# Layer 3 in another order: TensorE takes the next q product and the projection ahead of attention, VectorE the output ahead of the cap

## The chip, the core and the metric

The kernel runs on one core of one Trainium2 chip. The metric is the device time of one execution in microseconds (us). PE is TensorE, ACT is ScalarE, DVE is VectorE, POOL is GpSimd and SP is the queue of SyncE, which here only starts the stores. Each engine takes its own instructions in the order in which they stand, and they meet through semaphores: a wait holds the instruction that it stands at, and all that stand behind it on that engine.

## The reference

Four layers work on x, of shape 16 x 96 x 16 x 16 in float32. Each adds to x what it makes of the group norm of x: window attention, shifted window attention, a quantized depthwise and pointwise convolution, and a spiking linear attention. Only the last, layer 3, is touched:

```python
x = x + _L3_conv_ref(_gn(x), ...)          # _gn: 32 groups of 3 channels, per sample

def spike(x): return jnp.round(jnp.clip(x, 0.0, 4.0)) / 4.0
xs = spike(x)
q = spike(conv_bn(xs, q_w, ...)); k = spike(conv_bn(xs, k_w, ...)); v = spike(conv_bn(xs, v_w, ...))
kv   = jnp.einsum('bhnd,bhne->bhde', k, v)            # 8 heads of 12, 256 tokens
attn = jnp.einsum('bhnd,bhde->bhne', q, kv) * (scale * 2)
out  = conv_bn(spike(attn), p_w, ...)
```

`conv_bn` is a 1 x 1 convolution over the 96 channels with a scale and a shift for each.

## The kernel before

Channels lie on partitions and tokens on the free axis. Layer 3 works on pairs of samples (8 pairs, `PAIRS`), so that most instructions are 96 x 512. It is a software pipeline: `L3_STEPS` counts i from -3 to 8, and a step i works on several pairs at once. For pair j, the stages are:

- ACT norm (`act_l3_norm`, L1331, two instructions), then DVE cap at 4 (`dve_l3_spike`, L1338): the first spike. In step i it is done for pair i+3.
- PE q, k and v products (`pe_l3_qkv`, L1346, three matmuls each, since the weights are split in three parts), in banks 2, 3 and 4; ACT counts them (`act_l3_count`, L1355) and DVE caps them (`dve_l3_clip`, L1364). In step i for pair i+2.
- PE turns k and v (`pe_l3_turn`, L1373, eight transposes, bank 5), ACT copies them out (`act_l3_turn`, L1379), PE multiplies them (`pe_l3_kv`, L1385, four matmuls, bank 6), and DVE masks and splits the product with three instructions (`dve_l3_kv`, L1392, L1396, L1398). In step i for pair i+1.
- PE attention (`pe_l3_attn`, L1407, four matmuls, bank 0), ACT count (`act_l3_attn`, L1414), DVE cap (`dve_l3_attn`, L1419). In step i for pair i.
- PE projection (`pe_l3_proj`, L1427, three matmuls, bank 1), DVE output (`dve_l3_out`, L1442), then SP stores the pair. In step i for pair i-1. POOL puts x plus a shift into the output tile ahead of it (`pool_l3_bias`, L1437), once the tile's former store has landed.

The group norm is computed for the samples 0 to 7 and 8 to 15 apart. That of the second half, for pairs 4 to 7, falls into the first steps of layer 3: DVE `dve_norm_in` (L605 to L609) in step -1, one small PE matmul (`pe_group_norm`, L635), DVE `dve_norm_out` (L616 to L618) in step 0, POOL L624 and L627, and then ACT's norm of pair 4 in step 1.

The order is written out by hand in `pe_l3`, `act_l3` and `dve_l3`. Three waits matter below. The q product of a pair waits until all three counts of the pair before are done; k and v have no wait of their own:

```python
def pe_l3_qkv(pe, j, par, i0, i1):
    if i0 == 0:
        pe.wait_ge(l3["spike"], j + 1)
        wait(pe, l3["count"], j * 3)
...
def act_l3_attn(act, j, par):
    act.wait_ge(l3["attn"], j + 1)
...
def pe_l3_attn(pe, j, par):
    pe.wait_ge(l3["kv_step"], j * 3 + 3)
```

The order of ACT, which the change leaves alone, is: count of attention (pair i), q count (i+2), copy of the turned k and v (i+1), norm (i+3), k and v counts (i+2).

Of the kernel before, what the change touches and what calls it, by code (L numbers as in the profile page):

```python
# [142 lines left out]
def build(nc, a, out):  # L143

    ctx = ExitStack()
    with ctx:
# [20 lines left out]
        def const(name, rows=128):  # L167
            lo, hi = CONSTS[name]
            return cst[0:rows, lo:hi]
# [111 lines left out]
        def wait(eng, s, v):  # L281

            if not (isinstance(v, int) and v <= 0):
                return eng.wait_ge(s, v)
# [292 lines left out]
        def gn_count(layer, half):  # L577

            return layer * 2 + half + 1
# [53 lines left out]
        def pe_group_norm(pe, layer, half):  # L633
            pe.wait_ge(gn_step, (gn_count(layer, half) - 1) * STEPS + STEPS_IN)
            nc.tensor.matmul(ps_mix[0:C, 0:2 * HB], const("group_mean", C), gn_in[:, :], start=True, stop=True).then_inc(gn_pe, 1)  # L635
# [631 lines left out]
        def dve_l2_stats(dve, j):  # L1267
            dve.wait_ge(l2_res, j + 1)
            dve_stats(dve, 3, j * 2, 2)
# [64 lines left out]
        def dve_l3_spike(dve, j, par):  # L1334

            dve.wait_ge(l3["norm"], j * 2 + 2)
            wait(dve, l3["qkv"], j * 3 - 3)
            nc.vector.tensor_scalar(spike_in[par][0:C, :], xn3[par][:, :], 4, None, ALU.min).then_inc(l3["spike"], 1)  # L1338
# [5 lines that stand above are left out]
            for i in range(i0, i1):  # L1344
                for part in range(3):
                    last = nc.tensor.matmul(ps_qkv3[i][0:C, :], w3_parts[:, part, i * C:(i + 1) * C], spike_in[par][:, :],  # L1346
                                            start=(part == 0), stop=(part == 2))
                last.then_inc(l3["qkv"], 1)
# [9 lines left out]
        def dve_l3_clip(dve, j, par, i0, i1):  # L1358

            for i in range(i0, i1):  # L1360
                dve.wait_ge(l3["count"], j * 3 + (i + 1))
                if i == 0:
                    wait(dve, l3["attn"], j - 1)
                nc.vector.tensor_scalar(qkv3[par][:, i, :], count3[par][:, i, :], 4, None, ALU.min).then_inc(l3["clipped"], 1)  # L1364
# [3 lines left out]
        def pe_l3_turn(pe, j, par):  # L1368
            pe.wait_ge(l3["clipped"], j * 3 + 3)
            wait(pe, l3["turned_sb"], j)  # L1370
            for k in range(2):
                for b in range(4):
                    last = nc.tensor.transpose(turned[:, k, b, :], qkv3[par][:, 1 + k, b * 128:(b + 1) * 128], ident_b[:, :])  # L1373
            last.then_inc(l3["turned"], 1)
# [6 lines left out]
        def pe_l3_kv(pe, j, par):  # L1381
            pe.wait_ge(l3["turned_sb"], j + 1)
            wait(pe, l3["kv_step"], j * 3)
            for b in range(4):
                last = nc.tensor.matmul(ps_kv3[0:C, b // 2 * C:(b // 2 + 1) * C], kvT[:, 0, b, :], kvT[:, 1, b, :],  # L1385
                                        start=(b % 2 == 0), stop=(b % 2 == 1))
            last.then_inc(l3["kv"], 1)
# [12 lines left out]
        def pe_l3_attn(pe, j, par):  # L1400
            pe.wait_ge(l3["kv_step"], j * 3 + 3)
            wait(pe, l3["count_a"], j)
            if j == 0:
                pe.wait_ge(l2_y, PAIRS)
            for b in range(2):
                for part in range(2):
                    last = nc.tensor.matmul(ps_attn3[0:C, b * T:(b + 1) * T], kv_parts[:, part, b, :],  # L1407
                                            qkv3[par][:, 0, b * T:(b + 1) * T], start=(part == 0), stop=(part == 1))
            last.then_inc(l3["attn"], 1)
# [6 lines left out]
        def dve_l3_attn(dve, j, par):  # L1416
            dve.wait_ge(l3["count_a"], j + 1)
            wait(dve, l3["proj"], j)
            nc.vector.tensor_scalar(spike_a[0:C, :], count_a[:, :], 4, None, ALU.min).then_inc(l3["spike_a"], 1)  # L1419

        def pe_l3_proj(pe, j, par):
            pe.wait_ge(l3["spike_a"], j + 1)
            wait(pe, l3["out"], j)
            if j == 0:
                pe.wait_ge(l2_y, PAIRS)
            for part in range(3):
                last = nc.tensor.matmul(ps_proj3[0:C, :], w3_parts[:, part, 3 * C:4 * C], spike_a[:, :],  # L1427
                                        start=(part == 0), stop=(part == 2))
            last.then_inc(l3["proj"], 1)
# [9 lines left out]
        def dve_l3_out(dve, j, par):  # L1439
            dve.wait_ge(l3["proj"], j + 1)  # L1440
            dve.wait_ge(l3["x_bias"], j + 1)
            nc.vector.scalar_tensor_tensor(y_out[par][:, :], ps_proj3[0:C, :], bn_s4[:, 3:4], y_out[par][:, :],  # L1442
                                           ALU.mult, ALU.add).then_inc(l3["out"], 1)
# [9 lines left out]
        def pair3(j):  # L1453

            return [(j, j % 2)] if 0 <= j < PAIRS else []

        def pe_l3(pe, i):
            for at in pair3(i):
                pe_l3_attn(pe, *at)
            for at in pair3(i - 1):  # L1460
                pe_l3_proj(pe, *at)
            for at in pair3(i + 2):
                pe_l3_qkv(pe, *at, 0, 1)
            for at in pair3(i + 1):
                pe_l3_turn(pe, *at)
            for at in pair3(i + 2):
                pe_l3_qkv(pe, *at, 1, 2)
            for at in pair3(i + 1):
                pe_l3_kv(pe, *at)
            for at in pair3(i + 2):  # L1470
                pe_l3_qkv(pe, *at, 2, 3)
            if i == -1:
                pe_group_norm(pe, 3, 1)

        def act_l3(act, i):
            for at in pair3(i):
# [9 lines left out]
                act_l3_count(act, *at, 1, 3)  # L1486

        def dve_l3(dve, i):
            for at in pair3(i):
                dve_l3_attn(dve, *at)  # L1490
            for at in pair3(i - 1):
                dve_l3_out(dve, *at)
            for at in pair3(i + 2):
                dve_l3_clip(dve, *at, 0, 1)
            for at in pair3(i + 1):
                dve_l3_kv(dve, *at)
            for at in pair3(i + 3):
                dve_l3_spike(dve, *at)
            for at in pair3(i + 2):
                dve_l3_clip(dve, *at, 1, 3)  # L1500
            if i == -1:
                dve_l2_stats(dve, PAIRS - 1)
                dve_norm_in(dve, 3, 1)
            if i == 0:
                dve_norm_out(dve, 3, 1)
# [80 lines left out]
```

## Time and profile before

| | us |
|---|---|
| Time, median of 3 runs (lowest, highest) | 438.77 (437.97, 439.72) |
| The profiled execution: its own time | 439.99 |
| Its span, first to last instruction | 438.1 |
| PE busy | 382.5 (87%) |
| DVE busy | 320.0 (73%) |
| ACT busy | 246.3 (56%) |
| POOL busy | 197.1 (45%) |

The span is what the trace shows; the execution's own time has 1.9 us more around it. The busy shares are means over all four layers. Layer 3 starts near 384 us and has the last eighth of the span, so that its own rows say what bounds it. Times of rows are us from the start of the span.

### The profile page before, as it was taken

What the parts mean: (1) busy time and instruction counts of PE and PEld (TensorE: products, weight loads), DVE (VectorE), ACT (ScalarE), POOL (GpSimd) and SP (SyncE); (2) the same over time, 40 slices, a digit from 0 to 9 for tenths busy, and PEclk for the clock granted to TensorE, in tenths of its full rate; (3) what the DMA queues carried; (4) which work ended last, traced back from release to release, by engine and by line L of the source; (5) the groups of instructions that cost most, each with busy time, mean ns of one, the idle gap of its engine ahead of it and who ended that gap; (6) DMA issues with size and microseconds to landing.
All of it is one profiled execution on the core that took longest, in us unless ns stands there. A gap on an engine that the chain in (4) does not pass through costs nothing.

```text
span 438.1 us, 13521 instructions
## 1 busy us (share of the span) xinstructions
PE 382.5 (87%) x4971; PEld 282.5 (64%) x4971; DVE 320.0 (73%) x730; ACT 246.3 (56%) x554; POOL 197.1 (45%) x319
## 2 busy tenths in 40 slices
PE   0178599999999999999999999999999999858773
PEld 0168377888888787777777777777777533325441
DVE  0488288777787867878777777777878679965783
ACT  0010366878778675665666666666566455457871
POOL 8202056675666754445444444444544352442341
PEclk9999999999999999999999999999999999997996
DMA  8900000000000000000000000000000000000111
GB/s 290 166 9 1 0 4 1 4 0 0 0 0 0 3 2 3 2 1 1 2 3 1 0 0 0 0 0 1 1 2 3 1 0 0 1 0 18 39 37 54
DMA packets 8520, 7.15 MB, mean 16 GB/s; under 512 B 5058, under 2 KB 8130, under 8 KB 8354
## 3 DMA queue, kind: packets, MB, share of 16 engines
q1 hardware_dynamic: 3984, 5.26, 4.1%
q10 hardware_dynamic: 4498, 1.38, 1.8%
q8 instruction: 25, 0.41, 0.4%
q14 instruction: 13, 0.11, 0.1%
HBM read 5.06 MB, written 1.57 MB: 15 GB/s over the span
## 4 chain that ended last, share of the span: by engine, by line
PE 63%; DVE 16%; issue 9%; POOL 4%; DMA 3%; ACT 3%; DVEq 0%; POOLq 0%; ACTq 0%
PE bank L726 12%; PE bank L760 12%; PE bank L789 11%; PE bank L769 9%; PE bank L736 6%; DVE conv L1238 5%; PE bank L833 4%; PE bank L818 3%; DMA table<-in_L_conv_rpb_table 3%; POOL y_out L1437 2%; PE bank L555 2%; DVE stats L584 2%; DVE row_max L961 2%; PE bank L835 1%; PE bank L1346 1%
## 5 line engine op out<-in xcount | busy, mean ns | idle before, releaser
L999 POOL TENSOR_TENSOR probs<-probs,row_max 128x384 f32<-128x384 f32 x128 | 105.5, 830 | 128.4 <-DVE row_max L961 127.7
L957 DVE TENSOR_TENSOR probs<-bank,bias 128x384 f32<-128x384 f32 x128 | 65.4, 552 | 56.6 <-PE bank L760 56.4
L860 ACT ACTIVATE probsT<-bank 128x384 f32<-128x384 f32 x128 | 61.2, 492 | 63.7 <-PE bank L769 63.7
L961 DVE TENSOR_REDUCE row_max<-probs 128x6 f32<-128x384 f32 x128 | 68.2, 545 | 1.0
L769 PE MATMUL bank<-cst,probs 128*128 128x128 f32 x384 | 62.6, 280 | 0.0
L760 PE MATMUL bank<-k,q 64*64 64x128 f32 x1536 | 58.0, 282 | 3.7 <-ACT k L907 1.9
L789 PE MATMUL bank<-v,probsT 128*64 128x18 f32 (+1 forms) x1536 | 57.7, 219 | 1.2 <-DVE headsN L986 0.8
L760 PEld LDWEIGHTS bank<-k,q 64*64 64x64 f32 x1536 | 42.4, 135 | 25.3 <-issue 24.3
L789 PEld LDWEIGHTS bank<-v,probsT 128*64 128x64 f32 x1536 | 50.1, 137 | 12.6 <-issue 11.7
L923 DVE COPY v<-bank 64x384 f32<-64x384 f32 (+1 forms) x96 | 46.8, 487 | 9.6 <-PE bank L736 7.2
L769 PEld LDWEIGHTS bank<-cst,probs 128*128 128x128 f32 x384 | 44.4, 140 | 10.9 <-issue 5.0
L726 PE MATMUL bank<-xn,w 128*128 128x256 f32 x192 | 49.6, 381 | 0.0
L907 ACT ACTIVATE k<-bank,cst 128x256 f32<-128x256 f32 x96 | 40.6, 485 | 0.0
L726 PEld LDWEIGHTS bank<-xn,w 128*128 128x128 f32 x192 | 32.7, 190 | 2.5
L1009 POOL TENSOR_TENSOR x<-y_attn,rel_bc 96x96 f32<-96x96 f32 (+3 forms) x64 | 19.3, 333 | 26.3 <-ACT y_attn L877 26.3
L1238 DVE SCALAR_TENSOR_TENSOR conv<-pad,dw_u,conv 96x512 f32<-96x512 f32 x32 | 29.9, 935 | 1.0
L624 POOL TENSOR_TENSOR gn_rstd<-gn_veps,cst 96x8 f32<-96x8 f32 x8 | 13.4, 1676 | 35.9 <-DVE gn_veps L618 35.9
L1247 PE MATMUL bank<-pad,tapT 96*96 96x512 f32 x64 | 28.9, 594 | 0.0
L894 ACT ACTIVATE q<-bank,b_q,cst 128x256 f32<-128x256 f32 x48 | 25.2, 568 | 5.5 <-PE bank L726 5.4
L865 ACT COPY heads<-bank 128x384 f32<-128x384 f32 x32 | 15.5, 486 | 22.2 <-PE bank L818 22.2
L736 PE MATMUL bank<-w,xn 128*64 128x192 f32 x256 | 26.4, 327 | 0.0
L818 PE MATMUL bank<-cst,headsN 128*128 128x128 f32 (+1 forms) x128 | 22.9, 281 | 3.4 <-DVE gn_veps L618 2.8
(137 smaller groups left out, 581.4 us busy)
## 6 DMA issues: line engine op xcount, KB each, us to landing
rel_bc<-in_L_conv_rel_index SPq DMA_DIRECT2D x1, 2048.0 KB, 8.8
x<-in_x SPq DMA_DIRECT2D x4, 384.0 KB, 12.2
out_dram<-y_out SPq DMA_DIRECT2D x8, 192.0 KB, 2.1
w<-in_L_conv_w_qkv ACTq DMA_DIRECT2D x1, 432.0 KB, 4.9
cst<-in_consts ACTq DMA_DIRECT2D x1, 421.0 KB
p<-in_L_conv_w_out ACTq DMA_DIRECT2D x1, 144.0 KB, 4.7
pos<-in_L_conv_pos_emb SPq DMA_DIRECT2D x8, 2.0 KB
b_qk<-in_L_conv_qkv_b ACTq DMA_DIRECT2D x8, 0.1 KB, 6.8
```

The source lines that it names most:

```text
L726: last = nc.tensor.matmul(o[:, half * T:(half + 1) * T], w[:, col:col + 128], xn[par][:, :], start=True, stop=True)
L736: last = nc.tensor.matmul(o[h * WT:(h + 1) * WT, at_ * n:(at_ + 1) * n], xn[par][:, w * WT:(w + 1) * WT], w_v[:, h], start=True, stop=True)
L760: one = nc.tensor.matmul(ps_scores[u][c * WT:(c + 1) * WT, p * 128:(p + 1) * 128], q, k, start=True, stop=True)
L769: last = nc.tensor.transpose(ps_probsT[w % 2][:, p * 128:(p + 1) * 128], probs[w][:, 2 * p:2 * p + 2, :], ident)
L789: last = nc.tensor.matmul(ps_heads[c * WT:(c + 1) * WT, at_:at_ + n], probsT[2 * j + u][:, p * 128 + c * WT:p * 128 + (c + 1) * WT], v, st ...
L860: nc.scalar.activation(probsT[w][:, :], ps_probsT[w % 2][:, 0:NP * 128], ACT.Exp).then_inc(L.s.probsT_sb, 1)
L907: return nc.scalar.activation(dst, src, ACT.Copy, scale=scale)
L923: return nc.scalar.copy(dst, src) if eng == "act" else nc.vector.tensor_copy(dst, src)
L957: nc.vector.tensor_tensor(out, scores, b, ALU.add).then_inc(L.s.biased, 1)
L961: nc.vector.tensor_reduce(row_max[w][:, :], probs[w][:, :, :], AX.X, ALU.max).then_inc(L.s.maxed, 1)
L999: nc.gpsimd.tensor_tensor(probs[w][:, :, :], probs[w][:, :, :], by_row(row_max[w]), ALU.subtract).then_inc(L.s.shifted, 1)
L1238: nc.vector.scalar_tensor_tensor(y, tap_of(par, 1 + i), dw_u[:, 1 + i:2 + i], y, ALU.mult, ALU.add).then_inc(l2_tap, 1)
```

## The change

On PE, the q product of pair i+2 and the projection of pair i-1 are issued ahead of the attention of pair i. The small matmul of the second half's norm moves from the end of step -1 into step 0, behind the k product. On DVE, the output of pair i-1 is issued ahead of the cap of pair i. Nothing is computed otherwise, and ACT, POOL and SP keep their order.

```diff
         def pe_l3(pe, i):
+            for at in pair3(i + 2):
+                pe_l3_qkv(pe, *at, 0, 1)
+            for at in pair3(i - 1):
+                pe_l3_proj(pe, *at)
             for at in pair3(i):
                 pe_l3_attn(pe, *at)
-            for at in pair3(i - 1):
-                pe_l3_proj(pe, *at)
-            for at in pair3(i + 2):
-                pe_l3_qkv(pe, *at, 0, 1)
             for at in pair3(i + 1):
                 pe_l3_turn(pe, *at)
             for at in pair3(i + 2):
                 pe_l3_qkv(pe, *at, 1, 2)
+            if i == 0:
+                pe_group_norm(pe, 3, 1)
             for at in pair3(i + 1):
                 pe_l3_kv(pe, *at)
             for at in pair3(i + 2):
                 pe_l3_qkv(pe, *at, 2, 3)
-            if i == -1:
-                pe_group_norm(pe, 3, 1)
...
         def dve_l3(dve, i):
+            for at in pair3(i - 1):
+                dve_l3_out(dve, *at)
             for at in pair3(i):
                 dve_l3_attn(dve, *at)
-            for at in pair3(i - 1):
-                dve_l3_out(dve, *at)
```

In the fences below, banks 2, 3 and 4 are the q, k and v products, 0 is attention, 1 the projection, 5 the turned tiles, 6 their product and 7 the norm. First PE, from the k product of step -1 (pair 1) on. Before:

```order
L1346 MATMUL bank3<-spike_in1,w3_parts 96x512 x3
L1385 MATMUL bank6<-kvT 96x96 x4
L1346 MATMUL bank4<-spike_in1,w3_parts 96x512 x3
L635 MATMUL bank7<-gn_in,cst 96x16
L1407 MATMUL bank0<-qkv3_0,kv_parts 96x256 x4
L1346 MATMUL bank2<-spike_in0,w3_parts 96x512 x3
L1373 MATMUL bank5<-ident_b,qkv3_1 128x96 x8
L1346 MATMUL bank3<-spike_in0,w3_parts 96x512 x3
```

And now, from the v product of step -1 on:

```order
L1346 MATMUL bank4<-spike_in1,w3_parts 96x512 x3
L1346 MATMUL bank2<-spike_in0,w3_parts 96x512 x3
L1407 MATMUL bank0<-qkv3_0,kv_parts 96x256 x4
L1373 MATMUL bank5<-ident_b,qkv3_1 128x96 x8
L1346 MATMUL bank3<-spike_in0,w3_parts 96x512 x3
L635 MATMUL bank7<-gn_in,cst 96x16
L1385 MATMUL bank6<-kvT 96x96 x4
```

The norm's matmul no longer stands between step -1 and the first attention; the q product of pair 2 stands there. Next PE in a step in the middle, from one attention to the next. Before:

```order
L1407 MATMUL bank0<-qkv3_0,kv_parts 96x256 x4
L1427 MATMUL bank1<-spike_a,w3_parts 96x512 x3
L1346 MATMUL bank2<-spike_in0,w3_parts 96x512 x3
L1373 MATMUL bank5<-ident_b,qkv3_1 128x96 x8
L1346 MATMUL bank3<-spike_in0,w3_parts 96x512 x3
L1385 MATMUL bank6<-kvT 96x96 x4
L1346 MATMUL bank4<-spike_in0,w3_parts 96x512 x3
L1407 MATMUL bank0<-qkv3_1,kv_parts 96x256 x4
```

And now:

```order
L1407 MATMUL bank0<-qkv3_0,kv_parts 96x256 x4
L1373 MATMUL bank5<-ident_b,qkv3_1 128x96 x8
L1346 MATMUL bank3<-spike_in0,w3_parts 96x512 x3
L1385 MATMUL bank6<-kvT 96x96 x4
L1346 MATMUL bank4<-spike_in0,w3_parts 96x512 x3
L1346 MATMUL bank2<-spike_in1,w3_parts 96x512 x3
L1427 MATMUL bank1<-spike_a,w3_parts 96x512 x3
L1407 MATMUL bank0<-qkv3_1,kv_parts 96x256 x4
```

The projection and the next q product went from behind an attention to ahead of the following one.

## Rows read from the trace of the kernel before

**Rows 1.** Waits, 402 to 421 us: engine, line, releaser; total us, count, longest.

```profile
PE bank L1407 <- DVE kv_parts L1398: 2.3, 4, 0.7
```

**Rows 2.** Timeline of PE, one step: start us, us, engine, line, tiles, count, [idle].

```profile
410.42 0.64 PE L1407 MATMUL bank<-qkv,kv_parts 96*96 96x256 bf16 x4 [0.55 <-DVE kv_parts L1398]
410.90 0.81 PE L1427 MATMUL bank<-spike_a,w_parts 128*96 128x512 bf16 x3
411.55 0.81 PE L1346 MATMUL bank<-spike_in,w_parts 128*96 128x512 bf16 x3
412.19 0.51 PE L1373 MATMUL bank<-ident_b,qkv 96*128 96x96 bf16 x8
...
413.91 0.38 PE L1385 MATMUL bank<-kvT 128*96 128x96 bf16 x4 [0.56 <-ACT kvT L1379]
414.12 0.81 PE L1346 MATMUL bank<-spike_in,w_parts 128*96 128x512 bf16 x3
```

**Rows 3.** Timeline of ACT, same step, and the wait for the norm.

```profile
403.91 1.09 ACT L1331 ACTIVATE xn<-x,gn_shift,gn_rstd 96x256 int32<-96x256 f32 x2 [0.56 <-POOL gn_shift L627]
...
411.10 0.59 ACT L1414 ACTIVATE count_a<-bank 96x512 int32<-96x512 f32 x1
412.39 0.78 ACT L1355 ACTIVATE count<-bank,bn_b,bn_s 96x512 int32<-96x512 f32 x1 [0.70 <-PE bank L1346]
413.07 0.78 ACT L1379 COPY kvT<-bank 128x768 bf16<-128x768 bf16 x1
413.75 1.09 ACT L1331 ACTIVATE xn<-x,gn_shift,gn_rstd 96x256 int32<-96x256 f32 x2
```

**Rows 4.** Timeline of DVE, last of three kv instructions, same step.

```profile
415.18 0.35 DVE L1398 TENSOR_TENSOR kv_parts<-kv,kv_parts 96x192 bf16<-96x192 f32 x1
```

**Rows 5.** Timelines of ACT, then PE: the product released by a count.

```profile
404.91 1.42 ACT L1355 ACTIVATE count<-bank,bn_b,bn_s 96x512 int32<-96x512 f32 x2
...
406.48 0.82 PE L1346 MATMUL bank<-spike_in,w_parts 128*96 128x512 bf16 x3 [0.21 <-ACT count L1355]
```

**Rows 6.** Timelines of PE, then ACT: the first steps of the layer.

```profile
393.80 0.50 PE L635 MATMUL bank<-gn_in,cst 96*96 96x16 f32 x2 [3.24 <-DVE gn_in L609]
394.14 1.07 PE L1407 MATMUL bank<-qkv,kv_parts 96*96 96x256 bf16 x4
395.00 1.49 PE L1346 MATMUL bank<-spike_in,w_parts 128*96 128x512 bf16 x3
...
390.38 1.44 ACT L1355 ACTIVATE count<-bank,bn_b,bn_s 96x512 int32<-96x512 f32 x2
...
399.86 0.78 ACT L1355 ACTIVATE count<-bank,bn_b,bn_s 96x512 int32<-96x512 f32 x1 [0.22 <-PE bank L1346]
```

**Rows 7.** Timeline of POOL: the second half norm.

```profile
401.64 1.89 POOL L624 TENSOR_TENSOR gn_rstd<-gn_veps,cst 96x8 f32<-96x8 f32 x1 [11.75 <-DVE gn_veps L618]
```

**Rows 8.** Timelines of ACT, PE, DVE: the last steps.

```profile
419.91 1.43 ACT L1355 ACTIVATE count<-bank,bn_b,bn_s 96x512 int32<-96x512 f32 x2
...
425.19 0.77 ACT L1355 ACTIVATE count<-bank,bn_b,bn_s 96x512 int32<-96x512 f32 x1 [0.44 <-PE bank L1346]
...
429.85 0.76 PE L1407 MATMUL bank<-qkv,kv_parts 96*96 96x256 bf16 x4 [1.20 <-DVE kv_parts L1398]
...
432.00 0.43 DVE L1419 TENSOR_SCALAR spike_a<-count_a 96x512 bf16<-96x512 int32 x1 [2.20 <-PE bank L1427]
...
434.75 0.75 DVE L1442 SCALAR_TENSOR_TENSOR y_out<-bank,bn_s,y_out 96x512 f32<-96x512 f32 x1 [1.67 <-PE bank L1427]
```

**Rows 9.** Windows: length, then busy us (count) of PE, PEld, DVE, ACT, POOL, clock, DMA.

```profile
393.80:399.50 5.70, 5.70 (x27) 3.65 (x27) 1.46 (x4) 3.57 (x6) 0.00 (x0) 0.50 0.00 0
402.00:426.00 24.00, 18.16 (x130) 9.95 (x128) 19.00 (x43) 20.25 (x32) 9.61 (x7) 1.00 0.15 42
426.80:430.20 3.40, 1.31 (x16) 0.98 (x16) 2.23 (x6) 0.97 (x2) 0.61 (x1) 1.00 0.24 63
430.20:436.00 5.80, 3.17 (x9) 1.04 (x7) 1.83 (x3) 0.59 (x1) 1.56 (x1) 0.50 0.12 34
```

## The prediction

> **What bounds the kernel now.** I read the view of waits first, then the timelines of layer 3 engine by engine, then a few windows for the clock. From 402 to 426 us PE is busy 18.16 of 24 us, ACT 20.25 and DVE 19.00 [rows 9]: no engine is full, a ring of waits bounds the layer. PE waits four times for the last of the kv instructions of DVE, 2.3 us in all [rows 1]. One ring can be followed in [rows 2 to 4]: attention 410.42, projection 410.90, q product 411.55 to 412.36, q count on ACT at 412.39, copy of the turned tiles 413.07 to 413.85, kv product 413.91 to 414.29, DVE done at 415.53, next attention. That is 5.1 to 5.2 us. The v count of pair 2 ends at 399.86 + 0.78 = 400.64 [rows 6], that of pair 6 at 419.91 + 1.43 = 421.34 [rows 8]; four steps in 20.70 us, 5.18 each.
>
> The entry is a second limit. PE stands idle for 3.24 us, until 393.80, for the statistics of the second half; the first attention is queued behind that matmul and starts at 394.14 [rows 6]. And from 393.8 to 399.5 the granted clock is 0.50, the level of 1.2 GHz, against 1.00 (2.4 GHz) from 402 to 426 [rows 9]: three q, k or v matmuls take 1.49 us there [rows 6] and 0.81 later [rows 2].
>
> The change must be measured on ACT. Its order is count of attention, q count, copy, norm, k and v counts, and it waits for PE once, 0.70 us ahead of the q count [rows 3]. A q product in turn may start only when the three counts of the pair before are done, and [rows 5] shows that wait: counts end at 404.91 + 1.42 = 406.33, the product starts at 406.48, 0.15 later.
>
> **The entry: a gain of 3.1 us.** The counts of pair 1 end at 390.38 + 1.44 = 391.82 [rows 6]. Now the q product of pair 2 follows at +0.15 = 391.97; attention starts one group later (groups of this form start 0.65 apart, 410.90 to 411.55 [rows 2]), at 392.62, ends 0.64 later, and ACT takes it up 0.03 on (412.36 to 412.39 [rows 2, 3]): 393.29. Then ACT runs without a wait: 0.49 for the count of attention (0.59, less the 0.10 by which neighbours on ACT overlap), 0.68 q count, 0.68 copy, 1.00 norm (1.09 less the overlap), 1.42 for two counts. Sum 4.27, so the v count of pair 2 ends at 397.56 instead of 400.64: 3.08 us earlier. Half of this is the idle time, the other half the low clock, since PE's idle stretch is now 390.56 to 391.97, 1.4 us instead of 3.24. I take it that the clock stays up there; if it falls as before, some 1.1 us of q product and attention come back (below).
>
> The moved norm matmul costs nothing: its input was there at 393.80 less the handoff [rows 6], PE reaches it at about 394.1, between the k product and a kv product that waits for ACT's copy until 395.2. Behind it, POOL's result was ready 403.91 - 401.64 = 2.27 us after POOL began [rows 3, 7]. DVE reaches its part at the end of its step 0, behind the cap of the v count, about 398.5; so the norm is ready at 400.8, and ACT asks for it at 397.56 + 0.15 + 0.65 + 0.65 + 0.64 + 0.03 + 0.49 + 0.68 + 0.68 = 401.5. The wait of 0.56 us seen before [rows 3] is not there, with 0.7 us to spare. Each us beyond that slack would be one us of the whole.
>
> **The middle: a loss of 1.2 us per step.** Call T the end of a v count. PE may start the q product at T + 0.15. Before, attention had by then already run (it started at 410.42, the counts ended only near 411.1), so ACT went on at once with the count of attention. Now attention stands behind that q product and the projection: it starts at T + 0.15 + 0.65 + 0.65 = T + 1.45 and ends at T + 2.09. ACT's next instruction is the count of attention, so ACT, with all its counts behind it, stands idle for 2.12 us where it was idle for 0.70. Then 0.49 + 0.68 + 0.68 + 1.00 + 1.42 = 4.27 us of work and the next T. The new ring is 2.12 + 4.27 = 6.39 us, against 5.18. Everything else has room in it: the k and v groups follow the turn; the kv product at T + 4.13 and its DVE chain of 415.53 - 414.29 = 1.24 us [rows 2, 4] end at T + 5.75, and attention needs them at T + 7.84; the first spike of the pair to come ends some 0.4 later, and even at twice its length is there before T + 6.54. From 397.56, four such rings end at 423.12, against 421.34: the lead of 3.1 has become a lag of 1.8.
>
> The fifth has no norm in it. Copy at T + 3.29 to 4.07, kv product 4.13, v product 0.21 behind it to 5.15 (the spacing of [rows 2]), v count to 5.95: T5 = 429.07, against 425.19 + 0.77 = 425.96 [rows 8]. Lag 3.1.
>
> DVE's swap costs nothing: the projection is done at T + 1.6, the output's 0.75 us lie in the time in which DVE would wait for the count of attention until T + 2.7, and the cap needed that projection before as well. POOL has 14 of 24 us free [rows 9], so the residual that the output waits for, and SP's stores, are not moved into anything.
>
> **The tail: a gain of 2.6 us.** From T5 what remains is a bare chain: cap of the v count 0.43, turn 0.51, copy 0.78, kv product 0.38, DVE 1.24, attention 0.64, count 0.59, cap 0.43, projection 0.81, output 0.75 (forms of [rows 2 to 4, 8]), together 6.56, with eight handoffs of 0.03 to 0.06, 6.95. Before it took 434.75 + 0.75 - 425.96 = 9.54, because the cap of the last pair waited 2.20 us for the projection of the pair before, queued behind attention, and because the clock stood at 0.50 from 430.2 on [rows 8, 9]. Now that projection runs beside DVE's kv instructions. End of the last output: 429.07 + 6.95 = 436.02, against 435.50.
>
> **Sum at full clock:** -3.08 + 4 x 1.21 + 1.34 (the fifth step) - 2.59 = +0.5 us.
>
> **The clock.** This trace shows what lets it fall: 3.24 us of idle at the entry, but also 426.8 to 430.2, where PE was busy 1.31 of 3.40 us in pieces, the clock full within it and 0.50 right after [rows 9]. In the new ring PE works from T + 0.15 to 3.07, idles 1.06, works 1.02, and idles 1.39. The stretch of idle, work, idle is 3.47 us with 1.02 of work: emptier than the one ahead of the fall in the tail. There are five. Whether one is followed by a fall cannot be read from one trace; bounds are none and all five. A fall at the end of such a stretch hits just the part that the ring waits for: two groups of 1.49 for 0.81, and attention 1.07 for 0.64 [rows 2, 6], 1.79 in all, some 1.7 net of overlaps. The PE work of that slow step leaves it hardly idle, as from 393.8 to 399.5, behind which it rose. I take 1.2 falls, nearest to the tail's row: +2.0.
>
> Sum: +2.5 us on the profiled execution (span 440.6, its own time 442.5 with 1.9 around it). That execution was 1.22 above the median of the runs shown, which is itself less than their spread of 1.75; I put the difference on the median: 438.77 + 2.5 = 441.3 us.
>
> **Rivals.**
> - The clock holds. No PE pause is over 1.4 us, less than half of the entry's 3.24, and the pauses of 0.55 in the middle passed at full clock; against it, the emptier stretches above. Then +0.5: 439.3 us.
> - The clock falls in most steps, three or more times: 0.5 + 3 x 1.7 = +5.6, 444.4 us. For it: five empty stretches. Against: a slow step is a full one, after which the clock rises again, and the following stretch meets it at another place.
> - Not slower at all: the place is the head of ACT's queue. If the early q product and projection fill PE's wait of 0.55 us ahead of attention and the steps stay at 5.18, the lead at the entry is kept: 438.77 - 3.1 = 435.7 us. It decides at whether attention ends before the v count of the next pair does. For it speaks that PE does wait there in every step [rows 1]; against it, that the q product is released by that very v count [rows 5], which puts attention behind it without exception.
>
> The Trainium skill, "TensorE: Matmul & The Clock Gate", section "A second HAM failure mode: psum-queue depth-cycling", says that a matmul engine that micro-idles between groups often enough has its clock swing between both levels, and pays at each change. That is the rival of most steps, 444.4 us; the row of the tail agrees that small pieces with pauses suffice.
>
> **Chances.** One or two falls (+2.2 to +3.9), the forecast: 0.52. None: 0.27. Three or more: 0.14. The steps stay short: 0.07. About 0.5%, 2.2 us, is what a measurement of this kernel can tell from no change. Faster by more takes the last case: 0.06. Within: the case of no fall, the rest of the last case and the cheap end of the forecast (one fall that hits only part of the ring): 0.37. Slower: 0.57. The range, 438.7 to 444.2, leaves out the last case and the far half of the third. It holds the ring's own unknown too: a q product 0.06 instead of 0.15 behind the count (as the kv product behind the copy) takes off 0.5 in five steps.
>
> **What would show it.** In the profile after: first attention near 392.6 without idle for the statistics; the count of attention on ACT idle for about 2.1 us in each step, with PE attention as its releaser; steps of 6.4 us; the norm of pair 4 not waiting for POOL; PE's clock in the windows 400 to 430 at 1.00 but for one or two stretches; v counts of pairs 2 and 6 ending near 397.6 and 423 plus falls. The prediction is wrong if steps stay near 5.2 us, or if DVE or POOL is what ACT or PE waits for in the middle.

## The result, and the profile after

The changed kernel takes 444.36 us (median of 6 runs, 443.07 to 445.66), the kernel before 439.25 us in the same session (6 runs, 437.97 to 440.40). The ratio is 1.0118, with a 95% interval of 1.0088 to 1.0148: slower by 1.2%, 5.1 us. Forecast were 441.3 us, 2.5 us more than before, and a range up to 444.2: the sign was right, the size was half of what came. A second session gave 443.08 us (7 runs, 441.36 to 447.37) against 440.03 (13 runs), ratio 1.0071 (1.0043 to 1.0099): 3.1 us more, which lies inside the range. What the change costs is therefore known only to some 2 us; the spread of the runs, below, is a finding of its own. The profiled execution has a span of 442.7 us and a time of 444.59, against 438.1 and 439.99 before.

Two of the waits of the kernel after, from 402 to 421 us (engine, line, what it waited for; total us, count, longest):

```profile
ACT count_a L1414 <- PE bank L1407: 9.3, 3, 3.6
...
PE bank L1346 <- DVE spike_in L1338: 1.4, 1, 1.4
```

Before, PE's wait for the kv instructions of DVE stood there [rows 1], and ACT waited for q products. Now ACT waits for attention, 3 times, 9.3 us; only POOL's wait for the stores is longer in that view, and nothing waits for POOL there. The ring has moved to the head of ACT's queue, as forecast. The second line is new too: in one step the q product waited for the first spike on DVE, if only some hundredths longer than for the count.

The timeline of ACT after (start us, duration, engine, line, tiles, count, [idle before]):

```profile
394.11 0.59 ACT L1414 ACTIVATE count_a<-bank 96x512 int32<-96x512 f32 x1 [2.46 <-PE bank L1407]
...
396.94 1.43 ACT L1355 ACTIVATE count<-bank,bn_b,bn_s 96x512 int32<-96x512 f32 x2
402.00 0.59 ACT L1414 ACTIVATE count_a<-bank 96x512 int32<-96x512 f32 x1 [3.63 <-PE bank L1407]
...
404.82 1.43 ACT L1355 ACTIVATE count<-bank,bn_b,bn_s 96x512 int32<-96x512 f32 x2
408.35 0.59 ACT L1414 ACTIVATE count_a<-bank 96x512 int32<-96x512 f32 x1 [2.09 <-PE bank L1407]
...
411.18 1.43 ACT L1355 ACTIVATE count<-bank,bn_b,bn_s 96x512 int32<-96x512 f32 x2
416.21 0.59 ACT L1414 ACTIVATE count_a<-bank 96x512 int32<-96x512 f32 x1 [3.60 <-PE bank L1407]
...
419.04 1.43 ACT L1355 ACTIVATE count<-bank,bn_b,bn_s 96x512 int32<-96x512 f32 x2
...
425.39 1.43 ACT L1355 ACTIVATE count<-bank,bn_b,bn_s 96x512 int32<-96x512 f32 x2
...
432.02 0.77 ACT L1355 ACTIVATE count<-bank,bn_b,bn_s 96x512 int32<-96x512 f32 x1 [0.44 <-PE bank L1346]
```

The step at full clock: v counts end at 404.82 + 1.43 = 406.25 and at 411.18 + 1.43 = 412.61, 6.36 us apart; from 420.47 to 426.82 it is 6.35. Forecast: 6.39. ACT idles 2.09 us ahead of the count of attention, forecast 2.12; before it was 0.70 ahead of a q count [rows 3]. The other two of the four are 7.88 (398.37 to 406.25) and 7.86 (412.61 to 420.47), and there ACT idles 3.63 and 3.60.

The timeline of PE after says why:

```profile
391.80 1.42 PE L1346 MATMUL bank<-spike_in,w_parts 128*96 128x512 bf16 x3 [1.39 <-ACT count L1355]
393.01 1.06 PE L1407 MATMUL bank<-qkv,kv_parts 96*96 96x256 bf16 x4
...
398.51 1.31 PE L1346 MATMUL bank<-spike_in,w_parts 128*96 128x512 bf16 x3 [1.38 <-ACT count L1355]
399.62 1.49 PE L1427 MATMUL bank<-spike_a,w_parts 128*96 128x512 bf16 x3
400.90 1.06 PE L1407 MATMUL bank<-qkv,kv_parts 96*96 96x256 bf16 x4
...
406.40 0.82 PE L1346 MATMUL bank<-spike_in,w_parts 128*96 128x512 bf16 x3 [1.38 <-ACT count L1355]
407.06 0.81 PE L1427 MATMUL bank<-spike_a,w_parts 128*96 128x512 bf16 x3
407.71 0.60 PE L1407 MATMUL bank<-qkv,kv_parts 96*96 96x256 bf16 x4
...
410.34 0.38 PE L1385 MATMUL bank<-kvT 128*96 128x96 bf16 x4 [1.04 <-ACT kvT L1379]
...
412.79 1.51 PE L1346 MATMUL bank<-spike_in,w_parts 128*96 128x512 bf16 x3 [1.42 <-DVE spike_in L1338]
```

In the step at 406.40 the three products stand as forecast: q, projection 0.66 behind, attention 0.65 behind that, done at 408.31. In the step at 398.51 the same three last from 398.51 to 401.96, 3.45 instead of 1.91 us. The windows of the same trace (length; busy us and count of PE, PEld, DVE, ACT, POOL; granted clock, DMA share, GB/s) show the clock:

```profile
398.00:402.00 4.00, 3.48 (x14) 2.19 (x14) 1.86 (x6) 0.37 (x2) 1.86 (x2) 0.59 0.00 0
402.00:412.00 10.00, 6.03 (x46) 3.25 (x43) 5.73 (x14) 7.91 (x14) 2.67 (x2) 0.99 0.14 40
412.00:416.00 4.00, 3.21 (x10) 1.87 (x11) 1.77 (x5) 0.61 (x1) 0.46 (x1) 0.57 0.02 4
416.00:438.00 22.00, 13.53 (x102) 7.55 (x100) 13.98 (x33) 13.90 (x22) 6.12 (x4) 1.00 0.13 36
```

Between 402 and 412 it is 0.99 and between 416 and 438 it is 1.00, the level of 2.4 GHz; in the two windows with the slow products it is on the whole near half, the level of 1.2 GHz for most of them. What PE did ahead of each fall: a pause of 1.39, 1.38 and 1.42 us ahead of the q product, the entry's with them, as it stands in every step. The shorter pause ahead of the kv product was 1.04 before the last of them (410.34), but only 0.42 and 0.29 us before the other two.

### The profile page after: what moved, and what is told of

The parts are those of the page before. It is cut to its first block, busy times and chain, and to the rows that moved or that the text cites. A ratio compares the mean times of both kernels' runs of the same rounds, so it can differ in the third digit from the quotient of the medians.

```text
span 442.7 us, 13521 instructions
## 1 busy us (share of the span) xinstructions
PE 382.7 (86%) x4971; PEld 283.1 (64%) x4971; DVE 319.2 (72%) x730; ACT 245.2 (55%) x554; POOL 195.0 (44%) x319
## 3 DMA queue, kind: packets, MB, share of 16 engines
q10 hardware_dynamic: 4498, 1.38, 1.8%
## 4 chain that ended last, share of the span: by engine, by line
PE 65%; DVE 16%; issue 6%; ACT 6%; DMA 3%; POOL 2%; DVEq 0%; ACTq 0%; POOLq 0%
PE bank L726 12%; PE bank L760 12%; PE bank L789 11%; PE bank L769 9%; PE bank L736 6%; DVE conv L1238 5%; PE bank L833 4%; PE bank L818 3%; DMA table<-in_L_conv_rpb_table 3%; ACT count L1355 2%; PE bank L555 2%; PE bank L1346 2%; DVE stats L584 1%; DVE row_max L961 1%; ACT kvT L1379 1%
## 5 line engine op out<-in xcount | busy, mean ns | idle before, releaser
L1346 PE MATMUL bank<-spike_in,w_parts 128*96 128x512 bf16 x72 | 21.4, 415 | 9.3 <-ACT count L1355 6.5
```

## The experiments

In each, the time is the median of its runs, beside the kernel before in the same session: 440.00 us (17 runs) for the first four, 440.03 (13) for the second four, 439.68 (12) for the last. Each expectation sets a theory A against a rival B. Behind every A stands the prediction's picture with more falls of the clock: ACT's ring of 6.4 us, and falls behind PE's pauses.

### PE's pauses filled

```diff
+        def pe_fill(pe, b, n):
+            for _ in range(n):
+                nc.tensor.matmul(bank[b][0:C, 0:384], w3_parts[:, 0, 0:C], w3_parts[:, 0, :], start=True, stop=True)
...
+            if 0 <= i <= 4:
+                pe_fill(pe, 4, 5)
             for at in pair3(i + 1):
                 pe_l3_kv(pe, *at)
             for at in pair3(i + 2):
                 pe_l3_qkv(pe, *at, 2, 3)
+            if -1 <= i <= 4:
+                pe_fill(pe, 0, 7)
```

> The changed kernel, with idle matmuls of 96x384 (results never read) where TensorE would pause: seven between the v product and the next q product in steps -1 to 4, five ahead of the kv product in steps 0 to 4; they end before the waits they cover. Theory A (the ring of 6.4 us, plus three falls of the clock of 0.97, 1.49 and 1.49 us): granted clock 1.00 from 390 to 433 us, every step 6.3 to 6.4 us, time 444.4 - 3.9 = 440.5 (439.5 to 441.5). Theory B (the falls only accompany the waits, or matmuls to fill cost as much as they save): 444 or more, some steps still near 7.9.

Measured: 441.89 us (6 runs, 441.56 to 442.47), ratio 1.0055 (1.0037 to 1.0073). Timelines of PE (L1459 is the fill) and ACT, and windows, of the filled kernel:

```profile
409.02 1.30 PE L1459 MATMUL bank<-w_parts 128*96 128x384 bf16 x7
...
406.16 0.59 ACT L1414 ACTIVATE count_a<-bank 96x512 int32<-96x512 f32 x1 [2.09 <-PE bank L1407]
...
412.59 0.59 ACT L1414 ACTIVATE count_a<-bank 96x512 int32<-96x512 f32 x1 [2.17 <-PE bank L1407]
...
418.99 0.59 ACT L1414 ACTIVATE count_a<-bank 96x512 int32<-96x512 f32 x1 [2.14 <-PE bank L1407]
...
425.34 0.59 ACT L1414 ACTIVATE count_a<-bank 96x512 int32<-96x512 f32 x1 [2.09 <-PE bank L1407]
...
390.00:433.00 43.00, 37.57 (x262) 23.41 (x259) 28.46 (x73) 28.11 (x46) 10.93 (x9) 1.00 0.10 29
433.00:439.00 6.00, 2.15 (x7) 0.82 (x7) 1.86 (x4) 0.59 (x1) 1.51 (x1) 0.64 0.23 66
```

From 390 to 433 us the clock is 1.00, and the counts of attention stand 6.43, 6.40 and 6.35 us apart. Theory A holds for the steps. It holds for the falls as well, as against theory B (the falls only accompany the waits): with 67 matmuls more on TensorE the median is below that of the changed kernel in both of its sessions (in the ratios it is clear against the first, 1.0118, and the intervals overlap against the second, 1.0071), and the runs lie 0.9 us apart where those of the changed kernel lie 2.6 and 6.0 apart. The time is 1.4 us above the expected 440.5 and just outside its range, 439.5 to 441.5. Part of that is the clock at the very end, where the last projection takes 1.51 us, a form of the low clock, instead of 0.85 in the profile after. The last steps have no fill, and without it the clock is low there in some executions and full in others.

### The order on ACT

```diff
         def act_l3(act, i):
-            for at in pair3(i):
-                act_l3_attn(act, *at)
             for at in pair3(i + 2):
                 act_l3_count(act, *at, 0, 1)
+            for at in pair3(i):
+                act_l3_attn(act, *at)
```

> The changed kernel, with ScalarE's q count of pair i+2 ahead of its count of attention of pair i. Theory A (what the new order costs stands at the head of ScalarE's queue): the q count fills 0.68 of the 2.1 us of idle time, a step is 6.4 - 0.7 = 5.7 us, five steps give 3.4 us: 441.0 (440 to 442.5, the clock may fall as often). Theory B (the q product's wait for the three counts sets the step, whatever ScalarE's order): steps stay at 6.4, 444.4.

Measured: 438.44 us (12 runs, 436.83 to 442.44), ratio 0.9969 (0.9946 to 0.9993). The timelines of ACT and, at the entry, PE:

```profile
398.08 0.77 ACT L1355 ACTIVATE count<-bank,bn_b,bn_s 96x512 int32<-96x512 f32 x1 [1.00 <-PE bank L1346]
399.17 0.59 ACT L1414 ACTIVATE count_a<-bank 96x512 int32<-96x512 f32 x1 [0.31 <-PE bank L1407]
...
403.79 0.77 ACT L1355 ACTIVATE count<-bank,bn_b,bn_s 96x512 int32<-96x512 f32 x1 [1.00 <-PE bank L1346]
...
391.96 0.82 PE L1346 MATMUL bank<-spike_in,w_parts 128*96 128x512 bf16 x3 [1.39 <-ACT count L1355]
```

The q count now lies in the wait, and the step is 5.71 us (398.08 to 403.79), as expected. The kernel before has not changed on ACT; it is the new PE order that needs another ACT order. The time came out 2.6 us below the expected, and below its range of 440 to 442.5; how much of this is fewer falls is not shown, as only one execution has a trace (it has one fall in the middle, and took 440.12, with 3.0 us around its span where the other eleven runs have 1.8 to 1.9). The last row matters for the clock: up to there PE has the order and the pauses of the changed kernel, and yet the clock stays up at this entry, 0.82 us for the q product where it took 1.42.

### The norm's matmul alone

```diff
--- before
+            if i == 0:
+                pe_group_norm(pe, 3, 1)
             for at in pair3(i + 1):
                 pe_l3_kv(pe, *at)
             for at in pair3(i + 2):
                 pe_l3_qkv(pe, *at, 2, 3)
-            if i == -1:
-                pe_group_norm(pe, 3, 1)
```

> The kernel before, with the second half norm's matmul in step 0 alone: TensorE and VectorE keep their old order of attention, projection, q product. Theory A (the moved matmul is worth the whole gain at the entry, some 3 to 4 us, and the steps stay at 5.2 us): 435.3 (434.5 to 436.5). Theory B (the gain is given back when ScalarE waits for the norm of pair 4, 0.6 us before and then some 3): 438 to 439.

Measured: 435.40 us (6 runs), ratio 0.9902 (0.9884 to 0.9920): 4.6 us faster than before. Timelines of ACT and PE:

```profile
400.56 1.09 ACT L1331 ACTIVATE xn<-x,gn_shift,gn_rstd 96x256 int32<-96x256 f32 x2 [0.54 <-POOL gn_shift L627]
...
391.73 0.64 PE L1407 MATMUL bank<-qkv,kv_parts 96*96 96x256 bf16 x4 [0.48 <-DVE kv_parts L1398]
```

Attention of pair 0 starts at 391.73 instead of 394.14 [rows 6], the clock never falls before the tail in this trace, and ACT waits 0.54 us for the norm of pair 4, not 3: the whole chain of the norm moved with the rest. So the change holds one edit that is worth 1%, and the rest of it costs more than that.

### The q product back behind attention

```diff
         def pe_l3(pe, i):
-            for at in pair3(i + 2):
-                pe_l3_qkv(pe, *at, 0, 1)
             for at in pair3(i - 1):
                 pe_l3_proj(pe, *at)
             for at in pair3(i):
                 pe_l3_attn(pe, *at)
+            for at in pair3(i + 2):
+                pe_l3_qkv(pe, *at, 0, 1)
```

> The changed kernel, with the q product back behind attention; the projection stays ahead of attention. Theory A (the q product alone puts attention behind the v count; the projection ahead of attention fills a pause): steps of 4.8 to 5.0 us, 433.5 (432.5 to 435). Theory B (each of the two products ahead of attention costs its 0.65 us): steps of 5.7 us, 441.

Measured: 434.00 us (5 runs), ratio 0.9870 (0.9849 to 0.9891). Timelines of PE and ACT:

```profile
406.40 0.64 PE L1407 MATMUL bank<-qkv,kv_parts 96*96 96x256 bf16 x4
407.25 0.82 PE L1346 MATMUL bank<-spike_in,w_parts 128*96 128x512 bf16 x3 [0.20 <-ACT count L1355]
...
402.22 0.58 ACT L1414 ACTIVATE count_a<-bank 96x512 int32<-96x512 f32 x1
...
407.08 0.59 ACT L1414 ACTIVATE count_a<-bank 96x512 int32<-96x512 f32 x1
```

Theory A holds: steps of 4.8 to 4.9 us (5.5 in the one that waits for the norm of pair 4). The projection ahead of attention fills the pause in which PE waited for DVE [rows 1, 2], since it needs nothing of this step. The q product needs the v count of the pair before, which is the end of the ring, and so it is the one that may not stand there.

### The changed kernel once more

> The changed kernel once more, beside the three that follow. Theory A (a step of 6.4 us at full clock, and falls of the clock behind the pauses, at most one per step): v counts 6.3 to 6.4 us apart, or 7.9 where the clock is 0.50, two to four such stretches; 444.4 +- 1. Theory B (the three falls seen were one unlucky execution): one stretch or none, 441.

Measured: 443.08 us (7 runs, 441.36 to 447.37), as told above. The profiled execution was the slowest, 447.37: steps of 7.96, 6.34, 8.37 and 6.34 us. Its window from 390 to 433 us, and below it that of the next experiment, where only VectorE's order differs:

```profile
390.00:433.00 43.00, 29.88 (x174) 17.31 (x175) 24.35 (x63) 26.33 (x44) 8.75 (x8) 0.84 0.09 24
```

```profile
390.00:433.00 43.00, 28.09 (x192) 16.31 (x190) 26.89 (x72) 27.91 (x45) 10.35 (x7) 0.96 0.09 26
```

0.84 and 0.96: the same PE program, with the same pauses, was met by low stretches at the entry and in two of the four steps with a norm in one trace, and at the entry alone in the other, where all four steps were 6.35. The mean granted clocks of the seven runs go from 0.975 (447.37 us) to 0.995 and 0.996 (441.36 and 441.44). Neither theory holds as it was written. Theory A had 444.4 +- 1, and the median is 1.3 below that; theory B had 441, one stretch or none, and two of the seven runs come close to it. What A says of the steps is there in the trace, and falls are there again, but how many there are is different in each execution, and they spread the runs over 6 us.

### VectorE's order back

```diff
         def dve_l3(dve, i):
-            for at in pair3(i - 1):
-                dve_l3_out(dve, *at)
             for at in pair3(i):
                 dve_l3_attn(dve, *at)
+            for at in pair3(i - 1):
+                dve_l3_out(dve, *at)
```

> The changed kernel with VectorE's old order (cap of pair i ahead of the output of pair i-1). Theory A (in the middle VectorE has room; at the end the last projection waits for the output of pair 6, which then stands behind the last cap): steps as before, the last projection 0.6 us later: +0.6, 445.0. Theory B (the output only moves inside VectorE's idle time): 0, 444.4.

Measured: 444.20 us (6 runs, 442.03 to 446.04), ratio 1.0103 (1.0079 to 1.0128). The two theories cannot be told apart in a spread of 4 us, so the same edit was made in the filled kernel:

> The filled form of the changed kernel with VectorE's old order of output and cap. Theory A (the swap is worth what it lets the last projection start earlier): 441.9 + 0.5 = 442.4. Theory B (nothing): 441.9.

Measured: 441.41 us (6 runs, 440.91 to 441.89), ratio 1.0048 (1.0032 to 1.0065), against 1.0055 (1.0037 to 1.0073) with the new order: no difference, and the expected 0.5 is not there. PE and DVE in the trace:

```profile
434.58 1.49 PE L1427 MATMUL bank<-spike_a,w_parts 128*96 128x512 bf16 x3 [1.99 <-DVE y_out L1442]
...
427.50 0.26 DVE L1396 CAST kv_parts<-kv 96x192 bf16<-96x192 f32 x1
```

The wait that was expected is there: the last projection stands 1.99 us for the output of pair 6. But the last attention starts 431.95 - 428.47 = 3.48 us behind the last v count, against 433.08 - 429.17 = 3.91 with the new order, where the last turn waits for VectorE. VectorE is late there because its cast and its two caps behind it take longer, 0.47 and 1.06 us instead of 0.26 and 0.86, while POOL's residual runs beside them, from 427.89 on; with the old order it starts at 428.57, behind the cast. One takes back most of the other.

### The norm's matmul back, the projection back

```diff
-            if i == 0:
-                pe_group_norm(pe, 3, 1)
             for at in pair3(i + 1):
                 pe_l3_kv(pe, *at)
             for at in pair3(i + 2):
                 pe_l3_qkv(pe, *at, 2, 3)
+            if i == -1:
+                pe_group_norm(pe, 3, 1)
```

> The changed kernel with the norm's matmul back at the end of step -1. Theory A (TensorE waits for the statistics until 393.8 with the q product of pair 2 queued behind, and starts it at 394.0 on the low clock): first count of attention near 396.3 instead of 394.1, +2.2 or more: 446.6 (446 to 448). Theory B (later pauses hide it): 444.4.

Measured: 445.65 us (5 runs, 444.54 to 447.18), ratio 1.0141 (1.0118 to 1.0163). The first count of attention:

```profile
395.36 0.59 ACT L1414 ACTIVATE count_a<-bank 96x512 int32<-96x512 f32 x1 [3.94 <-PE bank L1407]
```

Against 394.11 it is 1.25 us later, not 2.2, and the time is just below the expected 446 to 448. In the new order the moved matmul is worth 1.3 to 2.6 us (444.36 and 443.08 against 445.65; the intervals overlap in the first case), less than the 4.6 in the old one. In the traces, the old order is then free of falls up to the tail, and in the new one the entry has one in both traces of the changed kernel and in that with VectorE's order back. It need not be there: with ACT's order swapped, PE's program up to the entry is the same, and the clock stays up. So this explains the difference for some executions; that it explains all of it is not shown.

In the next one only the projection went back:

```diff
             for at in pair3(i + 2):
                 pe_l3_qkv(pe, *at, 0, 1)
-            for at in pair3(i - 1):
-                pe_l3_proj(pe, *at)
             for at in pair3(i):
                 pe_l3_attn(pe, *at)
+            for at in pair3(i - 1):
+                pe_l3_proj(pe, *at)
```

> The changed kernel with the projection behind attention; the q product stays ahead of it. Theory A (each product ahead of attention costs ScalarE its 0.65 us per step, as both stand between v count and attention): steps of 5.75 us, 0.65 x 5 = 3.2 less, but the last steps have the projection of pair 6 behind attention, +1: 442.2 (441 to 443.5). Theory B (the q product alone makes the ring, the projection is hidden): steps of 6.4, 444.4 or more.

Measured: 441.79 us (7 runs, 440.71 to 442.30), ratio 1.0041 (1.0023 to 1.0058). ACT:

```profile
405.81 0.59 ACT L1414 ACTIVATE count_a<-bank 96x512 int32<-96x512 f32 x1 [1.44 <-PE bank L1407]
...
411.51 0.59 ACT L1414 ACTIVATE count_a<-bank 96x512 int32<-96x512 f32 x1 [1.44 <-PE bank L1407]
```

5.70 us a step instead of 6.36, theory A: with the q product between the v count and attention, the projection beside it costs its 0.65 us as well. The seven runs have 2.5 to 3.2 us around their spans, where most others have 1.8 to 1.9, so that the time shows less of the gain than the steps do. By the steps, the projection ahead of attention is a gain without the q product there (4.8 us), and a loss with it.

### Which pause

Two kernels had the fill in one of the two pauses only: in the long one of 1.4 us ahead of the q product, or in the short one of 1.0 us ahead of the kv product.

```diff
-            if 0 <= i <= 4:
-                pe_fill(pe, 4, 5)
```

> The changed kernel with fill in the long pause only (1.4 us, between the v product and the next q product); the pause of 1.0 us ahead of the kv product stays empty. Theory A (the whole stretch of pause, work, pause brings the fall, either fill ends it): steps 6.35 to 6.45, 442. Theory B (each pause counts by itself): falls go on, 443 or more, runs over 2 us apart.

```diff
-            if -1 <= i <= 4:
-                pe_fill(pe, 0, 7)
```

> The changed kernel with fill in the short pause only (1.0 us, ahead of the kv product); the pause of 1.4 us stays empty. Theory A (the whole stretch counts): no fall in the middle, but at the entry, where the pause of 1.4 stands without a filled neighbour: 442 to 443. Theory B (the long pause alone suffices for a fall): 444.

Measured: with the long pause filled 441.60 us (6 runs, 441.12 to 442.29), ratio 1.0052 (1.0035 to 1.0070), as with both. With the short one filled 441.61 us (7 runs, 440.31 to 443.50), ratio 1.0062 (1.0040 to 1.0085). The medians do not tell the two apart, and neither do the traces: both have 1.00 from 390 to 433 us. What differs is the spread, 1.2 us against 3.2, and the slow end: two of the seven runs with the short fill took 443.4 and 443.5 us at mean clocks of 0.987 and 0.988, and no run with the long fill is below 0.992. The short fill was expected at 442 to 443 us (a fall at the entry) or at 444, and neither came: in its trace the q product at the entry, behind an empty long pause, took 0.82 us, the form of the full clock. So falls seem to go on in some executions where the long pause stays empty. That the long pause is the one to fill is likely, but it is not shown.

Taken over all traces, the effect of the fill is clearer. In the two traces of the changed kernel, the one with VectorE's order back, the one with ACT's order swapped, and those with the norm's matmul or the projection back, PE has 35 pauses of 1.25 to 1.65 us ahead of a q product, and behind 10 of them the q product ran on the low clock. In the three kernels with this pause filled, none of 18 did.

### A version that beats both

The order of projection, attention, q product, and fill in the pauses of the last steps:

```diff
             for at in pair3(i - 1):
                 pe_l3_proj(pe, *at)
+            if i == 7:
+                pe_fill(pe, 2, 3)
             for at in pair3(i):
                 pe_l3_attn(pe, *at)
```

and likewise five ahead of the last kv product and eight ahead of the last projection.

> The kernel of projection, attention, q product, with idle matmuls of 96x384 (results never read) in TensorE's pauses of the last three steps: five ahead of the last kv product, three ahead of the last attention, eight ahead of the last projection. Theory A (the clock at the end costs 0.43 in the last attention and 0.7 in the last projection): 434.0 - 1.1 = 432.9. Theory B (the fill delays what follows it as much): 434.0.

Measured: 432.61 us (5 runs, 432.42 to 433.79), ratio 0.9855 (0.9835 to 0.9874): 7.1 us less than before, 10 to 12 less than the change. Timeline of PE and window:

```profile
425.07 1.47 PE L1459 MATMUL bank<-w_parts 128*96 128x384 bf16 x8
426.38 0.85 PE L1427 MATMUL bank<-spike_a,w_parts 128*96 128x512 bf16 x3
...
384.00:430.00 46.00, 35.49 (x242) 19.12 (x239) 32.67 (x81) 33.51 (x53) 17.51 (x11) 1.00 0.13 35
```

The clock stays at 1.00 through the window, and the last projection takes 0.85 us where it took 1.51 without the fill. All five runs have a mean clock of 1.00, those without the fill 0.990 to 0.994. Theory A has the time; the intervals of the two kernels' ratios overlap, though.

## Why the prediction was right and wrong, point by point

The mechanism was right: ACT waits for an attention that stands behind the v count. What failed is the price of the clock, in two steps. At the entry the prediction put it at nothing ("I take it that the clock stays up there"), and it cost 0.97 us; in the middle it took 1.2 falls, 2.04 us, and this execution had two, 2.89 us. The last output was forecast at 436.02 + 2.04 = 438.06 and ended at 440.11. Of these 2.05 us the entry is 0.97, the middle 0.85 and the tail 0.37; 0.14 goes the other way.

- **The ring on ACT.** Right: 6.36 and 6.35 us against a forecast of 6.39, 2.09 us of idle against 2.12, fifth step 5.97 against 5.95. The ACT swap (5.71) and the two PE orders (4.8, 5.70) moved it as its terms say.
- **The entry.** Here stood "I take it that the clock stays up there". It did not: q product and attention at 391.80 and 393.01 have 1.42 and 1.06 us, forms of the low clock [rows 6]. From the start of this trace, 0.16 us earlier, the v count of pair 2 was due at 397.40 and ended at 398.37: 0.97 late. With the pause filled the fall is gone, but it is gone as well in the trace with ACT's order swapped, which has the same pause. So it is a price that some executions pay and others do not. The prediction named it, "some 1.1 us", but gave it no place in the sum and no chance.
- **The middle.** "I take 1.2 falls" is the other step that failed. The profile has two there besides that of the entry, 28.45 us for four steps instead of 25.56: 2.89. What one costs was nearly right, 1.5 against 1.7. Three in all resembles the rival "three or more", given 0.14 and a time of 444.4, but that the measured median is the same is in part luck: the rival has all three in the ring, and starts from 438.77 where the kernel before measured 439.25. Nor would a larger number have been the cure. The three traces of this PE program had two, two and no falls in the middle, so 1.2 is near their mean; wrong was to treat the count as one number for all executions, with a range whose upper end, 444.2, three of the six runs passed. The prediction had also taken pause, work and pause together as what brings a fall. Before the falls seen the short pause was 0.29, 0.42 and 1.04 us, and only the long one, 1.38 to 1.42, is common to all three.
- **The tail.** 439.36 + 0.75 - 432.79 = 7.32 us against 6.95. The missing 0.37 is where the last turn waits for VectorE's cap.

```profile
433.72 0.51 PE L1373 MATMUL bank<-ident_b,qkv 96*128 96x96 bf16 x8 [0.35 <-DVE qkv L1364]
...
438.47 0.85 PE L1427 MATMUL bank<-spike_a,w_parts 128*96 128x512 bf16 x3 [1.14 <-DVE spike_a L1419]
...
431.82 0.46 DVE L1396 CAST kv_parts<-kv 96x192 bf16<-96x192 f32 x1
...
432.60 1.06 DVE L1364 TENSOR_SCALAR qkv<-count 96x512 bf16<-96x512 int32 x2
...
439.36 0.75 DVE L1442 SCALAR_TENSOR_TENSOR y_out<-bank,bn_s,y_out 96x512 f32<-96x512 f32 x1 [0.94 <-PE bank L1427]
```

Timelines of PE and DVE after: the turn at 433.72 comes 0.93 behind the last v count (432.79) where 0.53 was counted (handoff, cap, handoff). Ahead of it on VectorE stand a cast of 0.46 us that takes 0.26 elsewhere, and the two caps, 1.06 us instead of 0.74; POOL's residual runs from 431.49 to 433.05. The gain against 9.54 before was there, 2.2 us instead of 2.6. But a part of it was luck: the sum puts the whole tail at full clock, and this execution had that. In the second trace of the changed kernel the last attention took 1.09 us and the last projection 1.52, and from the v count to the end of the last output it was 8.75 us.
- **The sum.** On the last output of the profile: 436.02 was forecast without a fall; -0.16 for the earlier start, 0.97 for the entry, 2.89 for the middle, 0.02 and 0.37 for fifth step and tail make 440.11, which is where it ends.
- **The norm chain.** Right. POOL begins at 399.38 and ACT's norm of pair 4 follows its neighbour without idle:

```profile
399.38 1.66 POOL L624 TENSOR_TENSOR gn_rstd<-gn_veps,cst 96x8 f32<-96x8 f32 x1 [9.64 <-DVE gn_veps L618]
...
403.83 1.10 ACT L1331 ACTIVATE xn<-x,gn_shift,gn_rstd 96x256 int32<-96x256 f32 x2
```

Timelines of POOL and ACT after; before, the same row of ACT had 0.56 us of idle [rows 3]. The slack was larger than the forecast 0.7, as the low clock had put off ACT. In the filled kernel, without a fall, POOL is done at 400.46 + 0.45 = 400.91 and ACT comes at 401.64: 0.73 us.
- **VectorE's swap at nothing.** Right in size within what the filled pair can tell, 0.2%, though by a gain and a loss that cancel. "Not moved into anything" was not right: the earlier outputs let POOL's residual start beside VectorE's cast and first spike, which is what the last turn and some of the q products waited for (the spike at 412.00 took 0.73 us instead of 0.41).
- **The median.** The comparison was put on 438.77, the median of three runs; further runs had 439.25, 440.00, 440.03 and 439.68. Of before, too, the clock makes the spread: 437.95 us at a mean of 0.991, 440.76 at 0.983. With the filled kernel, whose middle has no fall, the difference is 1.9 us between the medians (2.4 by the ratio), not 0.5: 0.7 of it is the low clock of its last projection, 0.4 the turn. The rest, under 1 us, stays open.

The Trainium skill, "TensorE: Matmul & The Clock Gate", section "A second HAM failure mode: psum-queue depth-cycling", tells of a kernel whose engine idles briefly between its matmul groups, often enough that the clock swings between both levels. The trace agrees: 0.59, 0.99, 0.57 and 1.00 in the four windows of the profile after.

**What stays open** is at which of five equal stretches the clock falls. Three traces of one PE program gave two, two and no slow steps in the middle; nothing in the kernel tells them apart. Open is also whether the long pause brings the falls by itself.

## What to carry to other kernels

Before a matmul group is moved ahead of another to fill a pause, ask which event releases it: one that is released by the end of the loop's own ring (here the v count) holds back all that stands behind it, and the engine that waits for the group behind is the place to count, not the engine with the pause. A ring made longer costs twice where it leaves TensorE pauses: count the falls of its clock as a cost of their own, with bounds, and expect runs to spread. Take a change of several edits apart: here one of three was worth 1%, and hidden.

## What was not expected of the hardware

- The same PE program with the same pauses (1.0 us, 1.0 of work, 1.4, in each step) ran its steps at 6.35 us in one execution and two of four at 8.0 and 8.4 in another. The changed kernel took 441.36 to 447.37 us over seven runs.
- Idle matmuls of 96 x 384 in those pauses, whose results nobody reads, made the kernel faster: 1.0055 against 1.0118 and 1.0071 of before, with runs 0.9 us apart; filling only the longer pause did as well (1.0052), and behind that pause none of 18 q products ran on the low clock, against 10 of 35 without the fill.
- In the last steps of the best kernel, sixteen such matmuls took the mean clock from 0.990 to 0.994 up to 1.00; the medians are 1.4 us apart (434.00 and 432.61, two sessions; the intervals of the ratios, 0.9870 and 0.9855, overlap).
- A cast on VectorE of 0.26 us mostly took 0.46 to 0.47, and up to 0.70, when POOL's residual had begun before it, and a first spike 0.73 instead of 0.41. Where VectorE's spike had begun first, it kept its 0.42 us, and POOL's took 2.00 instead of 1.56.
